# One gathered edge in 25 is picked by TensorE instead, in the attention stages of a graph network

## The diff under test

Of the 25 edge columns of a group GpSimd now gathers 24. The last one is picked by TensorE. The node table stays in SBUF as three bf16 pieces that add up to its fp32 values (28 + 28 + 2 + 28 + 12 columns are split in turn by ScalarE and VectorE at the end of a node stage). VectorE copies the 25th index, broadcast to 128 x 128, TensorE transposes it into PSUM, and VectorE compares it with the node numbers, 14 of the 98 columns at a time, into bf16 one-hot matrices with three buffers. TensorE multiplies each of the 98 one-hot matrices with the 216 values of its node column and accumulates in PSUM; VectorE adds the three pieces into the row buffer. The matrices for group g + 2 are made behind the work on group g. The SBUF of the pieces was that of the layer's residual input, which is saved to HBM in the first node stage and loaded back in the last. A few semaphores of setup are released earlier.

```diff
+FEW = G - 1
+SLICE = 14
+SLICES = NJ // SLICE
+HOTS = 3
+PIECES = 3
...
+PIECE_PARTS = slices((28, 28, 2, 28, 12))
...
+    def pieces(self, J):
+
+        if J.stop <= CUT:
+            v, J = self.h_nodes[:, :, :].rearrange("p j c -> p (j c)").bitcast(BF16), J
+        else:
+            v, J = self.one_hot[:, :, :, :].rearrange("p s g c -> p (s g c)"), slice(J.start - CUT, J.stop - CUT)
+        n = PIECES * ROW
+        return v[:, J.start * n:J.stop * n].rearrange("p (j s c) -> p j s c", s=PIECES, c=ROW)
...
+    def hot_slices(self):
+
+        spare = self.one_hot[:, :, :, :].rearrange("p s g c -> p (s g c)")
+        at = (NJ - CUT) * PIECES * ROW
+        n = SLICE * P
+        return [v.rearrange("p (j e) -> p j e", e=P) for v in (self.dst_hi[:, 0:n], self.dst_lo[:, 0:n], spare[:, at:at + n])]
...
+                nc.vector.tensor_scalar(m.node_of[:, :], m.node_ids[:, :], -float(E), None, ALU.add)
...
+    def split_scalar(self, act):
+
+        nc, m = self.nc, self.m
+        act.wait_ge(self.part_ready, len(self.parts))
+        if self.layer == 0:
+            act.wait_ge(self.kept, 16)
+        for b, J in enumerate(PIECE_PARTS):
+            if b:
+                act.wait_ge(self.split, b)
+            nc.scalar.activation(self.rest_of(J), self.table[:, J, :], ACT.Copy)
+            nc.scalar.activation(m.pieces(J)[:, :, 0, :], self.table[:, J, :], ACT.Copy).then_inc(self.first_piece, 1)
+            act.wait_ge(self.first_rest, b + 1)
+            nc.scalar.activation(m.pieces(J)[:, :, 1, :], self.rest_of(J), ACT.Copy).then_inc(self.second_piece, 1)
+
+    def split_vector(self, dve):
+
+        nc, m = self.nc, self.m
+        for b, J in enumerate(PIECE_PARTS):
+            dve.wait_ge(self.first_piece, b + 1)
+            nc.vector.tensor_tensor(self.rest_of(J), self.rest_of(J), m.pieces(J)[:, :, 0, :], ALU.subtract).then_inc(self.first_rest, 1)
+            dve.wait_ge(self.second_piece, b + 1)
+            nc.vector.tensor_tensor(m.pieces(J)[:, :, 2, :], self.rest_of(J), m.pieces(J)[:, :, 1, :], ALU.subtract).then_inc(self.split, 1)
...
+            sp.dma_start(m.h_aside, m.h_nodes[:, :, :].rearrange("p j c -> p (j c)")).then_inc(self.kept, 16)
...
+            table.split_scalar(act)
...
+            table.split_vector(dve)
...
+    lane = m.chunk_tmp[:, 0, :]
+    hots = m.hot_slices()
+    ps_lane = m.psum[:, 2560:2560 + P]
+    ps_rows = [m.psum[:, 3072 + k * 512:3072 + k * 512 + PIECES * ROW].rearrange("p (s c) -> p s c", s=PIECES) for k in range(2)]
...
-                sp.wait_ge(gathered[q % 2], 16 * G * (2 * i + q // 2 + 1))
+                sp.wait_ge(gathered[q % 2], 16 * FEW * (2 * i + q // 2 + 1))
+                sp.wait_ge(spread, 4 * i + q + 1)
...
-                for t in range(G):
+                for t in range(FEW):
...
+            def spread_lane(g):
+                pe.wait_ge(lane_ready, g + 1)
+                nc.tensor.matmul(ps_lane, lane, m.ident[:, :], start=True, stop=True).then_inc(spread, 1)
+
+            def pick(k, g):
+                for b in range(SLICES):
+                    pe.wait_ge(hot_ready, SLICES * g + b + 1)
+                    for j in range(SLICE):
+                        node = b * SLICE + j
+                        done = nc.tensor.matmul(ps_rows[k].rearrange("p s c -> p (s c)"), hots[b % HOTS][:, j, :],
+                                                m.pieces(slice(node, node + 1)).rearrange("p j s c -> p (j s c)"),
+                                                start=node == 0, stop=node == NJ - 1)
+                    done.then_inc(hot_used, 1)
+
+            with pe.Fori(0, PAIRS) as i:
+                for k in range(2):
+                    spread_lane(2 * i + k)
+                    pick(k, 2 * i + k)
+            spread_lane(2 * PAIRS)
+            pick(0, 2 * PAIRS)
...
+            def lane_of(q, g, i):
+                dve.wait_ge(m.idx_in[q], 16 * (i + 1) + idx_loads(q, layer + 1))
+                nc.vector.tensor_copy(lane, m.idx[:, q, FEW:G].broadcast_to([P, P])).then_inc(lane_ready, 1)
+
+            def make_hot(g):
+                dve.wait_ge(spread, g + 1)
+                for b in range(SLICES):
+                    dve.wait_ge(hot_used, SLICES * g + (b + 1 if b else HOTS))
+                    nc.vector.tensor_tensor(hots[b % HOTS], along(ps_lane, 1, SLICE),
+                                            along(m.node_of[:, b * SLICE:(b + 1) * SLICE], 2, P),
+                                            ALU.is_equal).then_inc(hot_ready, 1)
+
+            def body(q, g, i, ahead=True):
+                k, n = q % 2, 2 * i + q // 2
+                if ahead:
+                    lane_of((q + 2) % AHEAD, g + 2, i + (q + 2) // AHEAD)
...
+                dve.wait_ge(hot_used, SLICES * (g + 1) + HOTS)
+                picked = rows_g[k][:, FEW, :]
+                nc.vector.tensor_copy(picked, ps_rows[k][:, 0, :])
+                for piece in range(1, PIECES):
+                    dve.drain()
+                    nc.vector.tensor_tensor(picked, picked, ps_rows[k][:, piece, :], ALU.add)
+                dve.drain()
+                dve.wait_ge(gathered[k], 16 * FEW * (n + 1))
...
+                    make_hot(g + 2)
+
+            for g in range(2):
+                lane_of(g, g, 0)
+                make_hot(g)
+            with dve.Fori(0, QUADS - 1) as i:
+                for q in range(AHEAD):
+                    body(q, 4 * i + q, i)
+            for q in range(AHEAD + 1):
+                g = 4 * (QUADS - 1) + q
+                body(q % AHEAD, g, QUADS - 1 + q // AHEAD, ahead=g + 2 < GROUPS)
...
+                sp.dma_start(m.h_nodes[:, :, :].rearrange("p j c -> p (j c)"), m.h_aside).then_inc(h_in, 16)
```

More of the change, by code:

```diff
@@ L13 @@
 GROUPS = CHUNK // G
+NP, NJ = 128, 98
+FULL = 112
+TAIL = N - (NP - 1) * NJ
 PAIRS = GROUPS // 2
@@ L16 @@
 AHEAD = 4
-NP, NJ = 128, 98
-FULL = 112
-TAIL = N - (NP - 1) * NJ
+FEW = G - 1
[3 more added lines that the diff above has]
+PIECES = 3
 HC = C + 1
@@ L57 @@
 IN, OUT = slices(IN_PARTS), slices(OUT_PARTS)
+CUT = 58
+PIECE_PARTS = slices((28, 28, 2, 28, 12))
 def width(J):
@@ L166, in __init__ @@
         self.h_nodes = sb("h_nodes", [NP, NJ, D])
+        self.node_of = sb("node_of", [NP, NJ])
+        self.h_aside = dram("h_aside", (NP, NJ * D))
         self.aside = sb("aside", [NP, NJ, H])
@@ L255, in setup @@
     ins = m.ins
+    sems = []
     def sem(name):
-        return ctx.enter_context(nc.semaphore(name))
+        sems.append(nc.alloc_semaphore(name=f"setup_{name}"))
+        return sems[-1]
     weights_in = sem("weights_in")
@@ L387, in _ @@
             dve.drain()
+    nc.clear_and_free_semaphores(sems)
+    nc.all_engine_barrier()
 def order_edges(nc, m):
@@ L1048, in __init__, with rest_of @@
         self.first = m.cols[:, 7, 0:H]
+        self.kept = sem("table_kept")
+        self.first_piece = sem("table_first_piece")
+        self.first_rest = sem("table_first_rest")
+        self.second_piece = sem("table_second_piece")
+        self.split = sem("table_split")
+        self.rest = m.psum[0:NP, 1024:3072]
+    def rest_of(self, J):
+        return self.rest[:, 0:width(J) * ROW].rearrange("p (j c) -> p j c", c=ROW)
+    def split_scalar(self, act):
[17 more added lines that the diff above has]
+            nc.vector.tensor_tensor(m.pieces(J)[:, :, 2, :], self.rest_of(J), m.pieces(J)[:, :, 1, :], ALU.subtract).then_inc(self.split, 1)
     def vector(self, dve, c):
@@ L1211, in attention_edges @@
     stored = [sem(f"stored{k}") for k in range(2)]
+    lane_ready = sem("lane_ready")
+    spread = sem("spread")
+    hot_ready = sem("hot_ready")
+    hot_used = sem("hot_used")
     W = G + 1
@@ L1293, in _ @@
             run_quads(pool, body)
+        @blk.tensor
+        def _(pe):
+            def spread_lane(g):
[16 more added lines that the diff above has]
+            pick(0, 2 * PAIRS)
         @blk.scalar
@@ L1342, in _ @@
             dve.sem_inc(carries_ready, 1)
+            dve.sem_inc(hot_used, HOTS)
             def flat(v):
                 return v.rearrange("p a g -> p (a g)")
-            def body(k, g, n):
+            def lane_of(q, g, i):
[12 more added lines that the diff above has]
+                    lane_of((q + 2) % AHEAD, g + 2, i + (q + 2) // AHEAD)
                 nc.vector.tensor_copy(adst_s[:, :, 0:1], adst[1 - k][:, :, G:W])
@@ L1359, in body @@
                 dve.drain()
-                dve.wait_ge(gathered[k], 16 * G * (n + 1))
+                dve.wait_ge(hot_used, SLICES * (g + 1) + HOTS)
[6 more added lines that the diff above has]
+                dve.wait_ge(gathered[k], 16 * FEW * (n + 1))
                 nc.vector.tensor_tensor(raw, rows_g[k][:, :, ACC:ROW].rearrange("p g h -> p h g"), edge_term, ALU.add)
@@ L1377, in body @@
                 dve.drain()
-            run(dve, body)
+                if ahead:
+                    make_hot(g + 2)
[8 more added lines that the diff above has]
```

(6 more changed lines are left out.)

## The computation

```python
h = (x @ W.T).reshape(n, H, C)
a_src = jnp.einsum('nhc,hc->nh', h, a_s)
a_dst = jnp.einsum('nhc,hc->nh', h, a_d)
alpha = leaky_relu(a_src[src] + a_dst[dst] + a_edge, 0.2)
amax = segment_max(alpha, dst, num_segments=n)
ex = jnp.exp(alpha - amax[dst])
den = segment_sum(ex, dst, num_segments=n)
alpha = ex / den[dst]
out = segment_sum(alpha[:, :, None] * h[src], dst, num_segments=n)
```

## The kernel as it stood

| | before |
|---|---|
| time, median of 3 runs | 12686.86 us |
| profiled execution, its own time | 12680.63 us |
| its span in the trace | 12678.8 us |
| GpSimd busy | 9411.5 us (74%) |
| VectorE busy | 4052.3 us (32%) |
| ScalarE busy | 2572.0 us (20%) |
| TensorE matmul busy | 2250.4 us (18%) |

### Profiler output for the unedited kernel

How to read it: one execution, slowest core, us unless ns; L and a number is a source line. 1 busy time by engine, 2 the same in 40 slices (tenths; PEclk the granted TensorE clock), 3 DMA queues, 4 the chain that set the end, 5 groups by cost and what they waited for, 6 DMA issues and landing times. The chain is left out here.

```text
span 12678.8 us, 53006 instructions
## 1 busy us (share of the span) xinstructions
PE 2250.4 (18%) x11423; PEld 1720.3 (14%) x11423; DVE 4052.3 (32%) x4428; ACT 2572.0 (20%) x2495; POOL 9411.5 (74%) x9882
## 2 busy tenths in 40 slices
PE   3555554444444200000000000030000000000001
PEld 3444443333333200000000000020000000000000
DVE  5555552111111233333333333223333333333333
ACT  1222222222221122222222222102222222222221
POOL 6777777777777777777777777667777777777775
PEclk7666665555555555555555555555555555555555
DMA  4333333333332122222222222212222222222222
GB/s 135 78 78 78 81 81 79 78 78 78 80 80 54 39 61 61 61 62 63 61 61 61 61 61 61 69 25 61 61 61 61 61 61 61 64 61 61 61 61 54
DMA packets 517611, 841.97 MB, mean 66 GB/s; under 512 B 298777, under 2 KB 303484, under 8 KB 508842
## 3 DMA queue, kind: packets, MB, share of 16 engines
q0 software_dynamic: 315968, 344.49, 15.2%
q10 hardware_dynamic: 59980, 339.78, 6.8%
q1 hardware_dynamic: 141630, 157.35, 5.6%
HBM read 487.08 MB, written 358.60 MB: 67 GB/s over the span
## 5 line engine op out<-in xcount | busy, mean ns | idle before, releaser
L1290 POOL DMA_INDIRECT work<-att_table,idx x6250 | 5916.9, 947 | 1927.0 <-issue 1904.1
L726 POOL DMA_INDIRECT work<-relu_table,idx x3125 | 2955.9, 946 | 961.3 <-issue 952.0
L1361 DVE TENSOR_TENSOR work<-work 128x100 f32<-128x100 f32 x250 | 83.0, 332 | 4687.3 <-DMA work<-att_table,idx 4687.3
L1447 PE MATMUL psum<-ident,chunk_tmp 128*68 128x128 f32 x2 | 0.9, 426 | 7970.4 <-DVEq L1510 7970.4
L900 DVE TENSOR_TENSOR_SCAN work<-work,psum 128x1664 f32<-128x1664 f32 x125 | 452.5, 3620 | 2632.1 <-ACT psum L801 2632.1
L1447 PEld LDWEIGHTS psum<-ident,chunk_tmp 128*68 128x68 f32 x2 | 0.3, 132 | 7970.9 <-DVEq L1510 7970.9
L762 PE MATMUL psum<-w_edge,stream 65*128 65x64 f32 x6250 | 1043.9, 343 | 172.3 <-ACT psum L801 172.3
L768 PE MATMUL psum<-work,ident 128*128 128x512 f32 x1000 | 745.9, 901 | 1760.6 <-DMA work<-relu_table,idx 1760.6
L762 PEld LDWEIGHTS psum<-w_edge,stream 65*128 65x128 f32 x6250 | 1005.0, 255 | 332.4 <-ACT psum L801 330.8
L1376 DVE TENSOR_TENSOR_SCAN work<-work,psum 128x1768 f32<-128x1768 f32 x250 | 959.1, 3836 | 22.7
L1373 DVE TENSOR_TENSOR psum<-work,psum 128x1700 f32<-128x1700 f32 x250 | 799.2, 3197 | 430.5 <-ACT work L1309 430.5
(11 more groups left out here) (222 smaller groups left out, 2890.4 us busy)
## 6 DMA issues: line engine op xcount, KB each, us to landing
edge_rows<-work ACTq DMA_DIRECT2D x250, 900.0 KB, 3.7
stream<-in_edge_attr SPq DMA_DIRECT2D x125, 800.0 KB
edge_sums<-work ACTq DMA_DIRECT2D x125, 800.0 KB, 3.4
work<-att_table,idx POOLq DMA_INDIRECT x6250
work<-relu_table,idx POOLq DMA_INDIRECT x3125
work<-adst_edges SPq DMA_DIRECT2D x250, 50.0 KB, 1.8
work<-att_table SPq DMA_DIRECT2D x2, 3528.0 KB, 11.3
adst_edges<-work ACTq DMA_DIRECT2D x1, 6250.0 KB
```

The lines of the kernel that those rows point to most:

```text
L726: pool.indirect_dma_start(rows_g[k][:, t, :], None, m.relu_table, bass.IndirectOffsetOnAxis(m.idx[:, q, t:t + 1], 0)).then_inc(gathered[k] ...
L1290: pool.indirect_dma_start(rows_g[k][:, t, :], None, m.att_table, bass.IndirectOffsetOnAxis(m.idx[:, q, t:t + 1], 0)).then_inc(gathered[k], 16)
```

## On the chip

New time over old: 0.9768, so faster.

The changed kernel takes 12392.42 us (median of 4 runs, 12388.02 to 12394.89), the kernel before 12686.09 us (median of 4 runs, 12683.25 to 12687.3). The ratio is 0.9768, with a 95% interval of 0.9752 to 0.9785: 294 us, or 2.3%, faster. The profiled execution has a span of 12393.1 us against 12678.8 us, 285.7 us less.

What follows compares the result with a forecast made beforehand. GpSimd's row gathers were taken to set the pace in the two attention stages. From 12687 us, minus 312 for 250 fewer gathers, plus 5 for stage edges and larger loops, came 12380 us, range 12355 to 12490.

Steps and rivals of the forecast that it cites:

- What sets the pace: Attention stages: GpSimd's gathers run without waiting at 1.25 us each; 250 fewer save 312 us if nothing else becomes the limit.
- The new work is hidden in the groups: Attention groups: VectorE comes to 12.5 + 14.2 + 1.3 = 28.0 us, below the 30.0 us of 24 gathers.
- The compares: Attention groups: seven VectorE compares of 128x1792 cost about 2.03 us each, 14.2 us together.
- TensorE's part: Attention groups: 98 matmuls of 216 columns take some 9.5 us, twice that at half the clock, still hidden.
- Long VectorE work could hold up GpSimd: Attention groups: gathers half as long again during 14 us of compares, group 34.7 us, kernel about 13560 us; any slowdown over 0.2%: 0.07.
- The table split "stays off the path, as does saving the residual": Each node stage: about 40 us of VectorE and ScalarE work hides in 73 us of VectorE idling; residual saving hides too.
- 5 us for all edges: Whole kernel: the sum adds 5 us for edges of stages and the larger loops.

## Looking back

### Why the prediction was right, and where it was off

The prediction said 12380 us (12355 to 12490), and 12392.42 us was measured. The gain inside the attention stages came out as added up; the 12 us between the two are a cost at the edge of one stage that was taken too small.

**What sets the pace: right, and the main cause.** The prediction read from GpSimd's gathers, which follow each other at 1.25 us and wait for nothing, that they alone set the length of an attention group. The faster time comes from the 250 gathers that are no longer issued. With one gather less in a group and nothing put in its place, the kernel before took 12374.79 us against 12684.16 us, 309 us less, where 312 had been worked out. With all of the new work and all 25 gathers it took 12701.79 us, so the new work brings nothing by itself. In the traces the two attention stages of the changed kernel are together 311.9 us shorter.

**The new work is hidden in the groups: right.** The compares were priced at 2.03 us from the one-hot compares of the first stage; they take 2.02 us each and start 1.93 us apart, 13.6 us for seven and not 14.2. VectorE was to be occupied for 28.0 us of 30.0; it waits 3.0 us in a group of 30.0, so it is occupied for 27.0. That this room is real, and small, was shown by doing two of the seven compares twice: 4.2 us more of VectorE work in a group made the group 31.4 us and the kernel 12716.96 us, all of the gain lost. TensorE's part was sized too small, without effect: its 98 matmuls were put at 9.5 us, and it was busy for 3029.1 / 250 = 12.1 us in a group. Its 14 matmuls of a slice take 1.47 us at a granted clock of 1.00, less than a compare.

**Long VectorE work could hold up GpSimd: it did not.** This was the strongest way to the other side, at 13560 us. Gathers beside compares kept 947 ns, and with every added instruction in place 6250 gathers took 5913.7 us of busy and 1903.6 us of issue time, against 5916.9 and 1904.1 before. Yet the effect exists in this kernel. In the first node stage of the changed kernel (timeline) a VectorE operation with both inputs in SBUF (line 1249) runs beside a stretched gather, the second of two, and one with an input in PSUM (line 1252) beside gathers of the usual length:

```profile
4040.16 1.82 DVE L1249 TENSOR_TENSOR work<-work,h_nodes 128x1536 f32<-128x1536 f32 x1 [33.50 <-DMA work<-edge_sums,last_row]
4040.20 0.94 POOL L1201 DMA_INDIRECT work<-edge_sums,last_row  x1 [0.30 <-issue]
4041.45 1.36 POOL L1201 DMA_INDIRECT work<-edge_sums,last_row  x1 [0.30 <-issue]
...
4059.14 1.75 DVE L1252 TENSOR_TENSOR x_nodes<-x_nodes,psum 128x1536 f32<-128x1536 f32 x1 [17.16 <-PE psum L1042]
4059.33 0.94 POOL L1201 DMA_INDIRECT work<-edge_sums,last_row  x1 [0.30 <-issue]
4060.58 0.94 POOL L1201 DMA_INDIRECT work<-edge_sums,last_row  x1 [0.31 <-issue]
```

The compare reads the spread indices from PSUM and only the node numbers from SBUF, so it is of the second kind. From the first gather of that stage on, GpSimd's indirect DMAs beside the long operations with two SBUF inputs took 0.94 to 2.35 us, and those beside operations that read PSUM stayed at 0.94 to 0.97 us. The Trainium skill, page "SBUF — State Buffer", section "Who interferes with whom", says that a VectorE instruction with at most one SBUF input, outside its two-port modes, does not contend with GpSimd. The traces here agree, with the 0.94 us gathers beside line 1252 and beside the compares. A variant with the spread indices copied to SBUF was not run. That the PSUM input is what spares the gathers beside the compares is therefore argued from these rows and not shown, and what such a copy would cost in this kernel is open.

**The table split "stays off the path, as does saving the residual": wrong for the first node stage.** This is the step that failed, and the sum had only 5 us for all edges. The split (ScalarE and VectorE cut the node table into bf16 pieces at the end of a node stage) was priced at about 40 us and set against 73 us in which VectorE idles. These 73 us were read in the node stage between the attentions, and were then said of each node stage. In the first one VectorE idled only 26.6 us in the kernel before; its first instructions of the two attention stages there:

```profile
4278.03 0.06 DVE L1332 MEMSET work<- 128x4 f32 x1 [26.55 <-PEq L1124]
...
8535.55 0.06 DVE L1332 MEMSET work<- 128x4 f32 x1 [73.13 <-PEq L1429]
```

In the first node stage the split has to wait for the residual to land as well. Landing at 4264.7 plus 37 us of split gives 4301.6 us, so the first gather of the first attention stage came at 4304.6 us and not at 4280.6. In the node stage between, the split took the same 37 us (8331.6 to 8368.5), and GpSimd's wait before the next gather was 11.48 us against 11.45 before:

```profile
8367.41 1.06 DVE L1112 TENSOR_TENSOR one_hot<-psum,one_hot 128x864 bf16<-128x864 f32 x1 [0.96 <-ACT one_hot L1103]
```

```profile
8407.81 0.96 POOL L1367 DMA_INDIRECT work<-att_table,idx  x1 [11.48 <-DMA idx<-src_ordered]
```

The changed kernel took 17.6 us longer than the kernel with 24 gathers and nothing in place of the 25th, and the new work with all 25 gathers cost 17.6 us over the kernel before: both are this edge. In single traces of the two pairs the edge is 24 and 25 us, and the other stretches together are 2 and 5 us shorter, for which no run gives a cause. With the residual saved part by part the first gather came 6.8 us sooner, and the wait before it was 8.1 us shorter. Of the 24 us, 21 are the longer wait; the other 3 were there already when the first node stage began to gather (4008.97 us against 4005.70), 2.7 of them behind the last gather of the message stage, and no run takes them apart.

### What to carry to other kernels

Where one engine issues without waiting and the others wait for it, the price of one of its instructions times their number is what an offload can bring, however clumsy the work put in its place, as long as that fits into the idle time of one period: here 14.5 us of VectorE and 12 us of TensorE work in a group to save 1.25 us. Work out the remaining room in the same way (3.0 us here) before moving a second piece: 4.2 us more, 1.3 us a group over the gathers, took the whole gain away here. An idle time belongs to the stage in which it was read: the same 37 us of work were free in one node stage and cost 21 us in another, together with the wait for a transfer ahead of them, so check each place where a piece is put.

### What the runs showed of the hardware beyond that

A compare that follows another into the same buffer, with a drain between them, starts 2.10 us after it, against 1.94 us for one into the next buffer without a drain: 0.16 us more. Whether the drain or the shared buffer costs them was not taken apart.

TensorE's granted clock in the attention stages went from a mean of 0.50 of full speed, where it had nothing to do, to 0.71. Within a group it came idle for 16.75 us, did its first 14 matmuls in 2.70 us (193 ns each, at a granted clock of 0.50, the level of 1.2 GHz) and the later ones in 1.47 us (105 ns each, at 1.00, the level of 2.4 GHz). The slow start cost nothing, as VectorE's compares were slower still.
